# A recurrence's residual add moved from VectorE to a TensorE product with the identity and a ScalarE copy

**Profile.** The page is one execution under the profiler, slowest core; times in us unless marked ns, Lnnn a source line. Parts: engine busy times, 40 slices in busy tenths (PEclk is TensorE's granted clock), DMA queues, the critical chain, the costliest instruction groups (busy, mean ns, idle before and its releaser), DMA issues. The chain is left out here.

```text
span 1076.2 us, 38770 instructions
## 1 busy us (share of the span) xinstructions
PE 946.3 (88%) x11908; PEld 714.1 (66%) x11908; DVE 883.7 (82%) x3328; ACT 756.0 (70%) x1971; POOL 490.6 (46%) x949
## 2 busy tenths in 40 slices
PE   3699888888976999999999999877777699999997
PEld 1366655666654888888888888766566456666664
DVE  1888998999975878878788788689999688888884
ACT  1588888888864888887877888644444377777774
POOL 1666666666632233333333333255555354444442
PEclk9699999999987999999999999999999799999998
DMA  5700000000000322223222232200000000000000
GB/s 198 257 7 7 2 0 0 0 0 0 2 1 31 88 59 72 72 58 86 58 77 68 63 82 60 59 2 0 0 0 1 1 10 16 15 16 15 14 15 19
DMA packets 17987, 41.13 MB, mean 38 GB/s; under 512 B 5190, under 2 KB 8806, under 8 KB 17126
## 3 DMA queue, kind: packets, MB, share of 16 engines
q1 hardware_dynamic: 17344, 40.17, 12.6%
q10 hardware_dynamic: 576, 0.13, 0.1%
HBM read 36.34 MB, written 3.43 MB: 37 GB/s over the span
## 5 line engine op out<-in xcount | busy, mean ns | idle before, releaser
L1326 ACT ACTIVATE e_hidden<-bank,consts 128x372 f32<-128x372 f32 x512 | 264.5, 568 | 68.7 <-PE bank L1259 65.3
L1273 PE MATMUL bank<-e_hidden,consts 128*64 128x186 f32 x2048 | 206.3, 321 | 0.0
L1259 PE MATMUL bank<-e_xt,w_hi 128*64 128x372 f16 x1024 | 167.7, 324 | 0.0
L1259 PE MATMUL bank<-e_xt,w_lo 128*64 128x372 f16 x1024 | 167.6, 323 | 0.0
L258 POOL TENSOR_TENSOR var_eps<-variances,eps 93x4 f32<-93x4 f32 x128 | 37.4, 292 | 269.4 <-DVE variances L246 261.9
L1273 PEld LDWEIGHTS bank<-e_hidden,consts 128*64 128x64 f32 x2048 | 148.2, 136 | 13.8
L313 POOL TENSOR_TENSOR norm_parts<-normed,norm_parts 93x256 f16<-93x256 f32 x128 | 86.8, 678 | 111.1 <-DVE norm_parts L295 109.2
L262 POOL TENSOR_TENSOR rstd<-var_eps,neghalf 93x4 f32<-93x4 f32 x128 | 129.0, 1008 | 10.0
L1376 DVE SCALAR_TENSOR_TENSOR e_weighed<-bank,consts,e_weights 128x186 f32<-128x186 f32 x192 | 70.0, 407 | 43.3 <-PE bank L1273 40.9
L220 DVE BATCH_NORM_STATS2 stats<-residual 93x6 f32 (+1 forms) x512 | 86.3, 209 | 19.2 <-DMA residual<-tokens 18.9
L862 POOL TENSOR_TENSOR a_kmask<-a_k,consts 128x752 f32<-128x752 f32 x64 | 91.5, 1449 | 6.2 <-ACT a_k L761 5.6
(11 more groups left out here) (221 smaller groups left out, 2585.4 us busy)
## 6 DMA issues: line engine op xcount, KB each, us to landing
e_weights<-weights_by_expert SPq DMA_DIRECT2D x128, 186.0 KB, 3.6
pixels<-in_x SPq DMA_DIRECT2D x4, 1536.0 KB, 8.6
out<-residual SPq DMA_DIRECT2D x32, 93.0 KB
residual<-in_txt SPq DMA_DIRECT2D x2, 1232.0 KB
consts<-in_f SPq DMA_DIRECT2D x1, 2418.5 KB, 23.4
weights_by_expert<-e_wt SPq DMA_DIRECT2D x64, 5.8 KB
consts<-in_f SPq DMA_DIRECT2D x1, 500.5 KB, 3.7
residual<-tokens SPq DMA_DIRECT2D x12, 32.0 KB, 2.1
```

The source lines that it names most:

```text
L1259: last = nc.tensor.matmul(bank[HB + c % AHEAD][s * D:(s + 1) * D, 0:N], w[:, c * 128 + s * D:c * 128 + (s + 1) * D], xt[:, p, 0:N], start= ...
L1273: last = nc.tensor.matmul(of_pair(YB + j % 2)[s * D:(s + 1) * D, e, :], w2[:, c, :], hid[:, c % RING, s * HALF:(s + 1) * HALF], start=c % ...
L1326: nc.scalar.activation(hid[:, c % RING, :], bank[HB + c % AHEAD][:, 0:N], ACT.Gelu, bias=b1[:, c:c + 1], scale=1.0 / WS0).then_inc(s_g, 1)
```

**Old kernel.**

| | us |
|---|---|
| time, median of 3 runs | 1080.93 |
| the profiled execution, its own time | 1078.4 |
| its span in the trace | 1076.2 |
| TensorE busy (matmul) | 946.3 |
| VectorE busy | 883.7 |
| ScalarE busy | 756.0 |
| GpSimd busy | 490.6 |
| recurrence: first to last residual add | 711.9 to 852.1 |

**Computes.**

```python
xx = jnp.pad(x, ((0, 0), (1, 0), (0, 0)))[:, :-1]
xk = x * time_mix_k + xx * (1.0 - time_mix_k)       # xv and xr alike
k = jnp.exp(jnp.clip(xk @ Wk, -60.0, 30.0))
v = xv @ Wv
r = xr @ Wr
sum_k = jnp.cumsum(k, axis=1)
wkv = jnp.einsum('tu,buc->btc', W, k * v)           # W: lower triangular
rwkv = jax.nn.sigmoid(r) * wkv / sum_k
return rwkv @ Wo                                    # added to the residual
```

**Patch.** The residual of group i is multiplied by the identity (93 x 93, float32) into OUT as the first product of an accumulation; the two products with the output weights accumulate onto it. ScalarE copies the sum back to H, between the copy of the columns and the high half. The wait for `added` moves with the first product, and the VectorE add is gone.

```diff
@@ TensorE, output(g, p)
                 pe.wait_ge(s_rt, g + 1)
-
-                wait(pe, n.added, g)
                 for s in range(2):
                     last = nc.tensor.matmul(bank[OUT][0:T, s * 128:(s + 1) * 128], rt[:, p, s * T:(s + 1) * T],
-                                            k.c("wo"), start=True, stop=True)
+                                            k.c("wo"), start=False, stop=True, skip_group_check=True)
                 last.then_inc(s_out, 1)
+
+            def residual(g):
+                if not exists(g):
+                    return
+
+                wait(pe, n.added, g)
+                nc.tensor.matmul(bank[OUT][0:T, 0:GB * D], k.c("ident")[0:T, 0:T], k.H[:, group(g), :],
+                                 start=True, stop=True)
 
             def steps(i, p):
                 q = 1 - p
                 multiply(i + 2, p)
                 sums(i + 1, q)
                 turn_quotients(i, p)
+                residual(i)
                 output(i, p)
@@ ScalarE, steps(i, p)
                     nc.scalar.activation(xt[:, q, :, 1:TE], k.turned(XB), ACT.Copy).then_inc(s_xt, 1)
+                if exists(i):
+                    act.wait_ge(s_out, i + 1)
+                    nc.scalar.activation(k.H[:, group(i), :], bank[OUT][0:T, 0:GB * D].rearrange("p (b e) -> p b e", b=GB),
+                                         ACT.Copy).then_inc(n.added, 1)
                 n.high_by_scalar(act, i + 4, p)
@@ VectorE, steps(i, p)
-                if exists(i):
-                    dve.wait_ge(s_out, i + 1)
-                    nc.vector.tensor_tensor(k.H[:, group(i), :], k.H[:, group(i), :],
-                                            bank[OUT][0:T, 0:GB * D].rearrange("p (b e) -> p b e", b=GB),
-                                            ALU.add).then_inc(n.added, 1)
```

**Effect.** About level: a run takes 0.32% less time than it did.

| | before | changed |
|---|---|---|
| median of 16 runs each, same chip | 1080.5 us (1077.79 to 1084.39) | 1076.8 us (1073.99 to 1079.66) |
| ratio, 95% interval | | 0.9968 (0.9955 to 0.9982) |
| the profiled execution, its span | 1076.2 us | 1074.5 us |
| TensorE busy | 946.3 | 958.0 |
| VectorE busy | 883.7 | 881.3 |

The changed kernel is 3.7 us faster here. On another chip the same two kernels were 1.35 us apart, with a ratio of 0.9990 (0.9976 to 1.0004), an interval that includes no difference at all.

The account below looks back on a forecast made before the run. The prediction took a TensorE and ScalarE ring, just as full as VectorE, to bound the recurrence. From 1080.9 us it took 2.5 gained and added 1.5 lost: 1080 us, 8 times in 10 between 1073 and 1087.

Parts of the forecast that it names:

- VectorE looks like the limit and isn't alone: Recurrence: VectorE is busy 19.61 of 20 us, yet a second ring is just as full.
- the 9 us: Rival gain over 28 steady groups, VectorE alone as the limit: 1072 us; faster by over 0.5% was given 0.19.
- A second ring is just as full: One group's TensorE products and ScalarE copies and exponentials, without VectorE: about 4.5 us against a pitch of 4.6.
- VectorE's denominator waits for TensorE's sums: VectorE reads the denominator 0.04 us after the sums end; with the add gone it comes earlier and waits.
- 0.09 us a group: The most that removing the VectorE add can win in each group, 2.5 us in all.
- the 0.33 us: Cost of the 0.41 us VectorE add in a group's 4.6 us, as back-to-back starts overlap a little.
- the identity product would hide: Its 0.43 to 0.59 us fill TensorE's 0.49 us idle time before the output product; 0 to 0.08 us sticks out.
- Its 1.5 us in the sum: Loss added to the forecast; the identity product sticking out was put at up to 2 us in all.
- 0.59 less 0.49 us: Identity product's upper time on TensorE, against TensorE's idle time between the transposes and the output product.
- ScalarE's copy delays nothing: The copy, about 0.4 us, falls in ScalarE's idle time before the high half, about 0.8 us.
- The sum: Whole-kernel forecast: 1080.9 - 2.5 + 1.5, about 1080 us.
- the 2.5 us: Most that the groups can gain in all from the VectorE add's removal, at most 0.09 us each.

**Why the prediction held in its mechanism, and what it missed.**

**That VectorE looks like the limit and isn't alone** held. VectorE was busy for 98% of the stretch that was read (19.61 of 20 us), and the prediction rejected the 9 us that 0.33 us in each of 28 groups would give if VectorE alone set the pitch, which is the time from one group to the next. From ScalarE's copy of the turned quotients of group 0 to that of group 27 there are 27 steady steps. In them the change gained 0.42 and 0.46 us in two pairs of traces (123.93 to 123.51, 123.95 to 123.49), 0.016 us a step. The main cause of the small outcome is that VectorE's work alone doesn't make the pitch of 4.59 us: rings of dependencies across several engines are nearly as long. It is shown: with the ScalarE copy alone, without the identity product, the same 27 steps took 123.49 us, and with half of the reciprocal left out, 0.80 us less VectorE work in each group, they still took 122.78.

**"A second ring is just as full"** was right in that such rings hold the time, and too narrow in naming one, that of TensorE's products and ScalarE's copies and exponentials. In the changed kernel VectorE's denominator waits for TensorE's sums, as the prediction had it. The prediction put the ring at about 4.5 us and so allowed 0.09 us a group to be won, but the one step that it showed takes 4.70 us from multiplies to multiplies (775.45 to 780.15). With half of the reciprocal left out TensorE went from the multiplies to the sums without idle time, and the steps took 4.55 us on average (122.78 / 27): by that, an estimate, VectorE's relief could bring some 0.04 us a group and not 0.09. With half of the reciprocal gone and 4 of 16 multiplies left out of TensorE's ring as well, 0.33 us a group, the 27 steps took 122.07 us, only 0.71 us less than with half of the reciprocal alone. A third ring is read from that trace: the norm's own, over VectorE, ScalarE and GpSimd, which closes in 4.49 us. The prediction had not counted it. With such rings between 4.49 and 4.6 us, relief of one of them should bring no more than about 0.1 us a group, an estimate.

**Where the freed time went**: of the 0.33 us that the add cost VectorE's pitch, 0.21 us are filled at once. The small sum over the statistics comes earlier and then lasts 377 instead of 163 ns, until GpSimd's subtraction ends (768.35 and 768.32 us). Of the rest, about half shows up as idle time ahead of the denominator, most of it waiting for TensorE's sums (2.2 us in 26 groups against 0.7 before, 0.06 us a group). The Trainium skill (SBUF — State Buffer, Who interferes with whom) states that a VectorE instruction with two SBUF inputs contends with a GpSimd instruction that reads SBUF, and that the shared port is an exclusive lock. The traces agree, in these 0.21 us and, with half of the reciprocal left out, in the 942 ns (408 before) that VectorE's normed product takes beside GpSimd's product of k and v.

**That the identity product would hide**, sticking out by 0 to 0.08 us a group, held at the low end: the 27 steps take 123.51 and 123.49 us with it and 123.49 without it. It used the idle time before the output product, 11.7 us in 26 groups before and 0.3 after. Its 1.5 us in the sum were too many (and 0.59 less 0.49 us would be 0.10, not 0.08). **That ScalarE's copy delays nothing** held too: it takes 372 ns, and the next multiplies wait for the columns copied before it, 0.76 us as ever.

**The sum** was 1080.9 - 2.5 + 1.5. Of the 2.5 us, 0.44 were there, and of the 1.5 none. **What it left out is the end of the stage.** From the copy of group 27 to the next stage the changed kernel took 18.16 and 18.86 us, the kernel before 19.75 and 19.82. In the last groups little work is left to cover TensorE's chain, and its clock shows: the output product (four matmul records) takes 1.16 us at the lower level (0.50 of full speed, 1.2 GHz) and 0.68 at the upper one.

Kernel before:

```profile
847.86 1.16 PE L1516 MATMUL bank<-consts,t_rwt 128*93 128x128 f32 x4 [0.41 <-ACT t_rwt L1541]
```

Changed kernel:

```profile
846.92 0.68 PE L1514 MATMUL bank<-consts,t_rwt 128*93 128x128 f32 x4
```

Whether the change keeps the clock up there stays open: its two traces had a granted clock of 0.92 and 0.72 in the stretch from 846 to 852 us, but with the identity product and a VectorE copy the clock fell to 0.50 as well, and the end took 20.03 us. The clock of whole runs leaves it open too: its mean was 0.968 or less in 31 of the 66 runs of the kernel before whose clock is on record, on three chips, and in none of 28 of the changed kernel, but also in only one of 12 with the identity product alone and one of 12 with the ScalarE copy alone, and these runs don't show in which stage it fell.

Open, too, is part of the 3.7 us. The two traces of the changed kernel have a stage that is 0.41 and 1.42 us shorter, and the first would be some 1.5 us shorter still with the entry of the others (13.64 us there against 12.0 to 12.2, where nothing of the change has begun; the clock was at 0.50 from 698 to 704 us, in the kernel before at 0.63 and 0.52 from 698 to 702). Some 1.4 to 2 us can so be laid to this stage, an estimate, and the 1.35 us between the two kernels on another chip are of that size, though not clear of the noise. The time ahead of the stage differs by 4.2 us between traces (694.74 to 698.92 us) whatever the kernel.

**What to carry to other kernels.**

An engine at 98% in a software pipeline may be filled by others' pace: before moving work off it, add up each ring of dependencies around the step, across all engines, and count how far the next shortest lies below the pitch. Work added to an idle gap on another engine is free as far as it ends before what ended the gap. When the expected gain is under 0.5%, look at the entry and the drain of the stage too, and take more than one trace of each kernel.

**What the runs showed of the hardware.**

- VectorE's sum of two SBUF inputs took 163 ns where it began within the last 0.08 us of GpSimd's subtraction or behind it (758.85 us, the subtraction ending at 758.92, in the kernel before), and a mean of 377 ns where it began in the midst of it, ending 0.01 to 0.03 us behind it each time from 720 to 840 us in the changed kernel; a normed product took 942 instead of 408 ns where it began 0.06 to 0.07 us after a GpSimd product. A busy VectorE row can so be a wait.
- TensorE's granted clock fell to its lower level at the entry of the stage in both traces of either kernel, where TensorE had stood idle for 1.99 to 2.00 us ahead of the last product of the stage before and twice for 0.79 to 0.93 us behind it. It fell in the last groups of the kernel before, where TensorE had stood idle for 2.13 us ahead of the sums; in the changed kernel it stood idle there for 2.19 us, and the clock stayed at 1.00 from 844 to 846 us all the same. Between two traces of the changed kernel the entry took 13.64 and 12.18 us.
